# Layer 0's pair products with stationary and moving operands exchanged

**Profile.** How to read it: one execution, slowest core, us unless ns; L and a number is a source line. 1 busy time by engine, 2 the same in 40 slices (tenths; PEclk the granted TensorE clock), 3 DMA queues, 4 the chain that set the end, 5 groups by cost and what they waited for, 6 DMA issues and landing times.

```text
span 256.8 us, 2630 instructions; the slowest of 8 cores (252.7 to 256.8 us)
## 1 busy us (share of the span) xinstructions
PE 233.4 (91%) x890; PEld 122.6 (48%) x890; DVE 179.0 (70%) x385; ACT 83.7 (33%) x184; POOL 46.4 (18%) x35
## 2 busy tenths in 40 slices
PE   5889999999999989999996999979999999788762
PEld 1354444444443344445663789566444376336520
DVE  2959956767567276999785467188999366878563
ACT  4343000000002106876773130345472612271121
POOL 5044067591000070700000000010064000000000
PEclk9979999999999999999999799999999999999995
DMA  7976999987684000003767012400000000000001
GB/s 156 279 201 166 273 283 305 354 247 216 196 243 128 0 0 1 0 0 127 160 206 165 0 64 85 104 6 0 3 0 1 0 0 0 3 0 0 1 0 31
DMA packets 8306, 25.70 MB, mean 100 GB/s; under 512 B 1280, under 2 KB 3168, under 8 KB 7904
## 3 DMA queue, kind: packets, MB, share of 16 engines
q1 hardware_dynamic: 8064, 25.24, 34.8%
q10 hardware_dynamic: 224, 0.25, 0.3%
HBM read 20.83 MB, written 3.87 MB: 96 GB/s over the span
## 4 chain that ended last, share of the span: by engine, by line
PE 68%; DVE 14%; ACT 5%; DMA 3%; issue 2%; SPq 2%; DVEq 0%; ACTq 0%
PE px L621 25%; PE px L669 9%; PE pa L890 2%; DMA split_dram<-ring 2%; SPq L506 2%; DVE stats L1365 1%; PE px L779 1%; DMA C_stacks<-split_dram 1%; PE px L977 1%; PE pa L601 1%; PE pc L955 1%; DVE arena L1483 1%; PE pc L601 1%; PE px L780 1%; PE px L781 1%
## 5 line engine op out<-in xcount | busy, mean ns | idle before, releaser
L621 PE MATMUL px<-ring,wsym 128*96 128x512 f32 x144 | 65.3, 599 | 0.0
L621 PEld LDWEIGHTS px<-ring,wsym 128*96 128x96 f32 x144 | 23.8, 165 | 32.3 <-issue 28.5
L1441 DVE TENSOR_TENSOR ring<-rep,ring 128x1024 f32<-128x1024 f32 x12 | 16.2, 1349 | 7.2 <-DMA ring<-pool_dram 6.9
L1075 ACT ACTIVATE arena<-pack 128x128 f32<-128x128 f32 x6 | 1.9, 389 | 56.9 <-DMA bkv<-b_kv_dram 56.9
L1461 DVE SCALAR_TENSOR_TENSOR pa<-arena,pack,pa 128x480 f32<-128x480 f32 (+2 forms) x21 | 18.5, 883 | 0.7
L1441 DVE TENSOR_TENSOR ring<-rep,pc 128x1024 f32<-128x1024 f32 x9 | 11.0, 1219 | 5.3 <-PE px L621 3.6
L567 PE MATMUL pc<-idle 128*128 128x512 bf16 x46 | 13.1, 424 | 1.3 <-POOL idle L1856 1.3
L669 PE MATMUL px<-arena,ring 128*128 128x512 f32 x32 | 13.9, 592 | 0.0
L732 PE MATMUL px<-pack,arena 128*128 128x384 f32 x32 | 13.2, 494 | 0.0
L1865 POOL TENSOR_TENSOR arena<-arena 128x480 f32<-128x480 f32 (+2 forms) x6 | 8.0, 1337 | 28.6 <-DMA arena<-pairs_dram 16.5
L1892 POOL MEMSET arena<- 128x204 f32 x2 | 0.6, 324 | 62.1 <-PE pb L785 62.0
(11 more groups left out here) (318 smaller groups left out, 455.5 us busy)
## 6 DMA issues: line engine op xcount, KB each, us to landing
ring<-pool_dram SPq DMA_DIRECT2D x12, 512.0 KB, 7.1
arena<-pairs_dram SPq DMA_DIRECT2D x3, 960.0 KB, 10.5
arena<-pairs_dram SPq DMA_DIRECT2D x2, 1152.0 KB, 12.6
pack<-pack_dram SPq DMA_DIRECT2D x4, 538.0 KB, 7.2
split_dram<-arena SPq DMA_DIRECT2D x3, 512.0 KB, 2.9
arena<-pairs_dram SPq DMA_DIRECT2D x1, 1344.0 KB, 13.6
pack<-pack_dram SPq DMA_DIRECT2D x2, 538.5 KB, 8.0
B_stacks<-split_dram SPq DMA_DIRECT2D x8, 128.0 KB, 4.1
```

The source lines that it names most:

```text
L621: return mm(px[0:C, h * HL:(h + 1) * HL], wsym[0:n, t * C:(t + 1) * C], slot(t, n)[:, h * HL:(h + 1) * HL], start=(t == 0), stop=(t == NPA ...
L1441: v.tensor_tensor(slot(n), row(rep, block), second, mul).then_inc(ev["pair_pp"], 1)
```

**Old kernel.**

| | us |
|---|---|
| median of 3 executions (range) | 257.78 (256.92 to 258.64) |
| profiled execution, its own time | 258.58 |
| its span, slowest core | 256.8 |
| spans of the 8 cores | 252.7 to 256.8 |
| TensorE matmul busy, weight load busy | 233.4, 122.6 |
| VectorE, ScalarE, GpSimd busy | 179.0, 83.7, 46.4 |

**Computes.**

```python
s = reduce_window(x, 0.0, add, (1, 1, 3, 3), (1, 1, 1, 1), ((0, 0), (0, 0), (1, 1), (1, 1)))
p = (s / 9.0).reshape(n, c, h * w).transpose(0, 2, 1)      # (n, tokens l, channels)
wm = weight * mask                                          # (o, c, d)
t = einsum('nlc,ocd->nlod', p, wm)
y = einsum('nlod,nld->nlo', t, p) + bias                    # (n, tokens, 96 outputs)
```

**Modification.** The tile of products becomes the stationary operand, 128 tokens at a time, and the 96 columns of weights move: px now holds 8 chunks of 128 tokens by 96 outputs. ScalarE copies the sums to SBUF (pair_sbuf) in three parts of 4, 2 and 2 chunks, and TensorE turns them back into pa by transposes: the first four ahead of the last tile of half 1, the others behind it. VectorE reads pa instead of px. The matmuls that fill waits around layer 1's first group norm write to px instead of pa, TensorE's wait for the setup transfers moves ahead of the first transposes, and the later count of the semaphore lm_tr is shifted by three.

```diff
@@ -392,6 +392,9 @@
 
 
         x_rows = pa[:, :].rearrange("p (c n) -> p c n", c=NCH)[:, :, 0:C]
+
+        pair_rows = px[:, :].rearrange("p (c n) -> p c n", c=NCH)[:, :, 0:C]
+        pair_sbuf = rows(2, 0.75).rearrange("p (c n) -> p c n", c=NCH)
 
         def y_row(c):
 
@@ -618,8 +621,10 @@
                 def pair_product(t, h):
 
                     n = len(PAIRS[t][0])
-                    return mm(px[0:C, h * HL:(h + 1) * HL], wsym[0:n, t * C:(t + 1) * C], slot(t, n)[:, h * HL:(h + 1) * HL],
-                              start=(t == 0), stop=(t == NPAIR - 1), skip_group_check=True)
+                    for c in range(4 * h, 4 * h + 4):
+                        last = mm(pair_rows[:, c, :], chunk(slot(t, n), c), wsym[0:n, t * C:(t + 1) * C],
+                                  start=(t == 0 and c % 4 == 0), stop=(t == NPAIR - 1), skip_group_check=True)
+                    return last
 
                 for t in range(NPAIR):
                     for i in range(NPC):
@@ -658,7 +663,19 @@
                 for h in range(2):
                     for t in range(NPAIR - LATE, NPAIR):
                         last = pair_product(t, h)
+                        if h and t == NPAIR - 2:
+                            pe.wait_ge(ev["setup_w"], SETUP)
+                            turned_pairs(0, range(4))
                     last.then_inc(ev["pair_mm"], 1)
+                turned_pairs(1, range(4, 6))
+                turned_pairs(2, range(6, 8))
+
+            def turned_pairs(n, which):
+
+                pe.wait_ge(ev["pair_row"], n + 1)
+                for c in which:
+                    last = pe.transpose(chunk(pa[0:C, :], c), pair_sbuf[:, c, :], KC["k_id"][:, :])
+                last.then_inc(ev["lm_tr"], 1)
 
             def convolve(pad, taps, diag, ready, done, which):
 
@@ -679,9 +696,9 @@
 
                 pe.wait_ge(ev["amax_in"], 1)
                 pe.transpose(amax_row, derived[:, D_AMAX:D_AMAX + 1], KC["k_id"][:, :]).then_inc(ev["prep_mm"], 1)
-                keep_warm(3, pa[:, HL:L])
-                group_norm("g1", 4, pa[:, HL:L])
-                keep_warm(8, pa[:, HL:L])
+                keep_warm(3, px[:, HL:L])
+                group_norm("g1", 4, px[:, HL:L])
+                keep_warm(8, px[:, HL:L])
 
 
                 xn = rows(20, 1, C)
@@ -1004,7 +1021,6 @@
             pe.wait_ge(ev["zeroed"], 1)
             layer0()
 
-            pe.wait_ge(ev["setup_w"], SETUP)
             layer1()
             pe.wait_ge(ev["setup"], 2)
             layers23()
@@ -1074,6 +1090,9 @@
                 for n in range(6):
                     fn(conv_diag[:, n * 128:(n + 1) * 128], KC["k_two"][:, :], ACT.Copy, scale=col("conv_pair", n)) \
                         .then_inc(ev["conv_diag"], 1)
+                for n, (done, which) in enumerate(((1, slice(0, 4)), (2, slice(4, 6)), (2, slice(6, 8)))):
+                    act.wait_ge(ev["pair_mm"], NPAIR - LATE + done)
+                    fn(pair_sbuf[:, which, :], pair_rows[:, which, :], ACT.Copy).then_inc(ev["pair_row"], 1)
 
             def layer1_in():
                 group_norm("g1", own)
@@ -1199,7 +1218,7 @@
             def columns(n):
 
                 cs, ps = PIECES[n]
-                act.wait_ge(ev["lm_tr"], n + 1)
+                act.wait_ge(ev["lm_tr"], 3 + n + 1)
                 for i, (p, m) in enumerate(((pc, 128), (px, EB))):
                     fn(yn[i][:, cs], p[0:m, ps], ACT.Identity, scale=col("ln_g", i, m), bias=col("ln_b", i, m)).then_inc(ev["lm_e"], 1)
 
@@ -1446,8 +1465,8 @@
                 first_constants()
 
                 for h, cs in halves:
-                    dve.wait_ge(ev["pair_mm"], NPAIR - LATE + h + 1)
-                    own(v.scalar_tensor_tensor(x0[:, cs], px[0:C, cs], col("bias0", 0, C), x0[:, cs], add, add))
+                    dve.wait_ge(ev["lm_tr"], 2 * h + 1)
+                    own(v.scalar_tensor_tensor(x0[:, cs], pa[0:C, cs], col("bias0", 0, C), x0[:, cs], add, add))
                     group_half("g1", h, x0, own)
 
             def depthwise(acc, pad, taps, weight, r0=0, r1=HW, first=True):
```

More of the change, by code:

```diff
@@ L189 @@
     *"p_high pooled split pool_out one_hot stack_in0 stack_in1 stack_in2 rep_ps rep_sb sel_ps ring0 ring1 ring2 ring3 opposite_in pair_pp".split(),
-    *"pair_mm".split(),
+    *"pair_mm pair_row".split(),
     *"pad_zero inproj in_copied in_first tap tap_add conv_diag conv conv_pe xi0 xi1 x_wh bc_hi bc_lo out_rows bc_in".split(),
```

**Outcome.** Change in run time: +2.9%.

The kernel takes 265.17 us (265.10 to 265.51, 3 executions) instead of 257.78: ratio 1.029, interval 1.0233 to 1.0347, that is 6.0 to 8.9 us more. The profiled execution took 265.51 us, its span 263.7 us.

The account below looks back on a forecast made before the run. TensorE's chain of pair products was taken to bound the kernel from about 17 to 90 us, after the change by weight loads; +2.7 us for products, +0.4 and +1.1 us for the exit gave +4.2 us, 262.0 us, range 256.5 to 269.

Parts of the forecast that it names:

- The pace of the products: Layer 0's pair products on TensorE: each record waits for its 128-column load, about 112 ns, 66.3 against 63.6 us, +2.7 us.
- The exit: Around layer 0's last product: four transposes ahead, +0.4 us; copies, two transposes and latency behind, about +1.1 us; nothing absorbs this.
- The sum: Whole kernel: slower products and the added work at layer 0's end together give +4.2 us, 262.0 us.
- loads would hide behind 96 moving columns: Pair products: 80 ns a record, 47 us; VectorE's products and transfers bind, about 247 us; chance of faster 0.14.
- load and product would overlap only in part: Pair products: upward error, 125 ns a record gives 270 us; no chance of its own, slower in all 0.66.

**Why the prediction was right in direction and range, and what it missed.**

**The pace of the products: the mechanism right, the size a little high.** The step said that the weight load of 128 columns would become the limit, at 112 ns a record, and the products take 2.7 us more. The trace after shows 111 ns, the weight load idle for 1.3 us in all. In cores that nothing else disturbed, the stretch from the first to the last product grew by 2.3 us (72.1 to 72.3 us before, 74.5 to 74.6 with the exchange and without the turning back). The kernel without the turning back, its code moved so that no stall interferes, took 2.9 us more than before by the ratio, 3.3 by the medians. Two cuts tell load from moving side: with 96 stationary columns the records came 85 ns apart, with 48 moving columns 112 ns apart as long as the clock was full, where the exchange as it is gave 111 ns. The Trainium skill, TensorE: Matmul & The Clock Gate, section LDWEIGHTS, gives a load in ns as its columns divided by 1.2, whatever the rows; by that figure 128 columns are an estimate of 107 ns. The trace agrees within 4 ns, with 111 ns from record to record.

**The exit: right.** Forecast were 0.4 us for four transposes and 1.1 us for copies, transposes and latency behind the last product. The trace shows 0.44 us, and VectorE's addition starting 1.09 us after the last product where it started about 0.05 us after it. Leaving the turning out shortened the way from the last product to layer 1's first products from 6.92 to 5.86 us in every core, and brought layer 1 forward by 1.3 us in the mean of the cores.

**The sum, +4.2 us and 262.0 us: missed by about 3 us.** The failed step is the sum itself, which took everything behind layer 0 to be merely shifted. The measured loss was 7.4 us. The missing part is in the main a stall of TensorE for 1.9 to 2.5 us in layer 1, behind the branch between two scans, and a stretch at half clock that follows it in six of the eight cores. The forecast range held 265.17 us, but its upper end stood for a load and a product that overlap only in part, and not for a stall; that the time fell inside it was luck in this respect. Shown by moving code that is never executed: 128 instructions added to the branch not taken make the stall vanish and bring the changed kernel from 265.17 to 262.62 us, near the 262.0 of the sum; about 140 instructions added there in the kernel before, which has nothing of the change, bring the stall about and take it from 257.5 to 261.27 us. The change makes TensorE's code some 900 instructions longer, 222 more products of two loads and two matmul records each and eight transposes. The Trainium skill, Runtime: NRT & Kernel Launch, section Instruction fetch mechanics, says that code is fetched in blocks of 16 KiB, 256 instructions; by that figure, as an estimate, about 140 of the 900 are left over whole blocks. That this places the landing of the jump shortly before the end of a block, and that the wait is for the next block, is inferred: from the effect of those 140 instructions in the kernel before, and from the 16 KB transfers on the code queue, the second of which comes 2.4 to 2.6 us before TensorE goes on in the slowest cores of both stalled kernels. What fills these 2.5 us is open.

**So the main cause of the loss.** The largest parts are two. The products are bound by loads of 128 columns (the exchange saved a quarter of the moving columns, but these weren't the limit any more), and the longer code puts a stall behind the branch. By the traces the products cost 2.3 us and the turning back 0.4 and 1.1 us, 3.8 us together.

The spans of the cores, in the mean of all eight and of all executions, show the whole. They are 253.9 us before and 258.7 in the changed kernel with the code moved, 4.8 us more; the kernel that also leaves out the turning back is 2.7 us above the kernel before on its chip (256.8 and 254.1). The changed kernel itself is at 261.3 us, so the stall with the half clock behind it costs 2.6 us. In the kernel before the same kind of stall costs 3.4 us by this mean and 3.8 us in the time of the slowest core. The parts come to 2.7 us for the products, 2.1 for the turning back and 2.6 for the stall, 7.4 us in all. Of the first two, 1 us more is lost than the 3.8 us that the traces locate; where it is lost stays open.

**The rivals.** That loads would hide behind 96 moving columns (80 ns a record, about 247 us) fell by the 111 ns. That load and product would overlap only in part (125 ns a record, 270 us) fell by the same number.

**What to carry to other kernels.**

Before exchanging the operands of a matmul, price both sides. Here a record cost the longer of its load and its moving time (111 ns with a load of 128 and 96 moving columns, 430 ns with a load of 96 and 512 moving), and a float32 product left two records, so 8 x 96 columns with loads of 128 took longer than 2 x 512 columns with loads of 96. When a change lengthens an engine's code ahead of a branch that is taken, look in the new trace for a wait for issue a few instructions behind the branch in all cores at once. Instructions in the branch not taken move the code behind it and add nothing that is executed. They serve to remove the stall, and to compare two kernels without it.

**What the runs showed of the hardware.**

Never-executed instructions changed the time by 2.5 us one way and 3.8 us the other, by a stall of about 2.2 us and a half clock after it. The stall was there in all sixteen cores of the two kernels that had it, the half clock in thirteen. In the three that kept the full clock (2.25, 1.86 and 2.50 us of stall) the stretch of 44 us that begins ahead of the stall took 1.2 to 1.9 us longer than without it. It took 2.9 to 3.6 us longer in the ten that fell to half for 3.4 us, and about 4.5 us longer in the three that fell for 6.8 us.

The clock can fall while TensorE is busy throughout. With 48 moving columns to each load of 128, products back to back, the granted clock went from 1.00 to 0.50 before 30 us in the slowest core and stayed there until layer 0 was over, more than 110 us later, and the kernel took 321.7 us (one execution). In the other cores it fell between 33 and 53 us, so not at a fixed point of the work, and in the core that fell last it came back at 134.7 us. With 96 moving columns to the same loads it stayed at 1.00 from 15 to 95 us in all eight cores. So a stream of products can lose the clock without a pause, and a change that leaves the loads and shrinks the moving side has to be looked at for it.
